# SyncE issues the refill's three Q loads ahead of the group's shift, and its K and V loads behind regrouping

## The diff under test

`load_operands` is cut in two functions. In an iteration with a refill SyncE first waits until the scores of all groups before g are done and issues the three loads of Q; then come the shift of g + 1 and regroup of g - 1; then it waits, as before, for the products with V of the groups before g, and issues the six loads of K and the load of V. The ten loads themselves are the same.

```diff
-        def load_operands(eng, b, p, loaded, begin=0, end=3):
+        def load_operands(eng, b, p, loaded):
+            load_queries(eng, b, p, loaded)
+            load_others(eng, b, p, loaded)
+
+        def load_queries(eng, b, p, loaded):
+            for blk in range(3):
                 rows = slice(QUAD * blk, QUAD * blk + 3 * DK)
                 eng.dma_start(Q[p][rows, :, :].rearrange("p h t -> p (h t)"),
                               q_parts[b, blk].rearrange("d h t -> d (h t)")[:, None, :].to_broadcast([DK, 3, NH * S])
                               ).then_inc(loaded[p], 16)
+
+        def load_others(eng, b, p, loaded):
+            for blk in range(3):
+                rows = slice(QUAD * blk, QUAD * blk + 3 * DK)
                 for n in (0, 1):
                     eng.dma_start(K[p][rows, n, :].rearrange("p (q t) -> p q t", q=T), ...)
-            if begin == 0:
-                eng.dma_start(V[p][:].rearrange("p t c -> p (t c)"), v_cols[b]).then_inc(loaded[p], 16)
+            eng.dma_start(V[p][:].rearrange("p t c -> p (t c)"), v_cols[b]).then_inc(loaded[p], 16)
...
                 for g in range(GROUPS):
                     b = g // NG + 1
+                    refill = g % NG == 0 and 2 <= b < B
+                    if refill:
+                        eng.wait_ge(score_done, START + g * T * 2)
+                        load_queries(eng, b, b % 2, batch_loaded)
                     if g + 1 < GROUPS:
                         shift(g + 1)
                     if 0 < g < GROUPS - 1:
                         regroup(g - 1)
-                    if g % NG == 0 and 2 <= b < B:
+                    if refill:
                         eng.wait_ge(pv_done, START + g * T * 2)
-                        load_operands(eng, b, b % 2, batch_loaded)
+                        load_others(eng, b, b % 2, batch_loaded)
```

More of the change, by code:

```diff
@@ L142, in adaln_block @@
         LOADS = 3 + 6 + 1
-        def load_operands(eng, b, p, loaded, begin=0, end=3):
-            for blk in range(begin, end):
+        def load_operands(eng, b, p, loaded):
[3 more added lines that the diff above has]
+            for blk in range(3):
                 rows = slice(QUAD * blk, QUAD * blk + 3 * DK)
@@ L1007, in _ @@
                 eng.wait_ge(cleared, START + 8)
-                load_operands(eng, 1, 1, batch_loaded, 0, 3)
+                load_operands(eng, 1, 1, batch_loaded)
                 eng.wait_ge(row_out, START + B)
```

## What the kernel has to compute

```python
h = _layernorm(x, axis=-1) * (1 + ca) + sa             # x is (8, 512, 128) fp32
# attention, per batch b and head h
q = (h @ Wq.T).reshape(B, S, NH, DK).transpose(0, 2, 1, 3)   # NH = 16, DK = 8
k = h @ Wk.T                                            # one head of keys
v = h @ Wv.T                                            # one head of values
dist = jnp.einsum('bhqd,bkd->bhqk', q, k) * scale
att = jnp.einsum('bhqk,bkd->bhqd', jax.nn.softmax(dist, axis=-1), v)
x = x + ga * att
h = _layernorm(x, axis=-1) * (1 + cb) + sb
# experts: the 2 best of 8 for each token, gelu(h @ w1.T + b1) @ w2.T + b2, weighted sum
x = x + gb * ffn(h)
```

## Where the time went without the edit

| what | value |
|---|---|
| time, median of 3 runs | 608.9 us (608.63 to 609.54) |
| profiled execution, time / span | 614.37 us / 612.6 us |
| PE, DVE, ACT, POOL busy, share of span | 89%, 82%, 71%, 50% |
| PE on the chain that ended last | 55% |
| DMA `Q<-max_parts` (the shift) on that chain | 3% |
| SyncE's queue at line 948 (issuing the shift) on that chain | 1% |
| loads of Q | 24, of 384 KB each |
| loads of K / of V | 48 of 24 KB / 8 of 64 KB |
| first score matmuls of group 4 (the first refill) start | 108.47 us |

### Profiler output for the unedited kernel

The page is one execution under the profiler, slowest core; times in us unless marked ns, Lnnn a source line. Parts: engine busy times, 40 slices in busy tenths (PEclk is TensorE's granted clock), DMA queues, the critical chain, the costliest instruction groups (busy, mean ns, idle before and its releaser), DMA issues.

```text
span 612.6 us, 21006 instructions
## 1 busy us (share of the span) xinstructions
PE 544.6 (89%) x7675; PEld 337.3 (55%) x7675; DVE 503.6 (82%) x1190; ACT 435.9 (71%) x724; POOL 306.5 (50%) x581
## 2 busy tenths in 40 slices
PE   2669999999999999999999999968886896999970
PEld 2222345555555545545545545425876885999960
DVE  5878999999999899899899899876564673755697
ACT  5674588889888889889888888768443432566661
POOL 2615010134475676675775766760555465455470
PEclk9888999999999999999999999989997998899995
DMA  6289500220310410401401401111322122232645
GB/s 191 64 275 353 137 8 13 52 59 10 76 42 23 103 33 24 115 23 28 112 23 27 116 18 28 28 41 42 84 71 65 57 73 74 76 86 60 202 139 176
DMA packets 54484, 49.44 MB, mean 81 GB/s; under 512 B 20224, under 2 KB 48944, under 8 KB 53664
## 3 DMA queue, kind: packets, MB, share of 16 engines
q1 hardware_dynamic: 46864, 36.89, 22.4%
q0 software_dynamic: 4320, 9.38, 4.7%
q10 hardware_dynamic: 3200, 1.84, 1.0%
HBM read 29.40 MB, written 17.10 MB: 76 GB/s over the span
## 4 chain that ended last, share of the span: by engine, by line
PE 55%; DVE 15%; POOL 6%; issue 6%; another core or an unknown queue 5%; DMA 4%; SPq 3%; ACT 3%; DVEq 1%; POOLq 0%; ACTq 0%
PE ps L1052 13%; PE ps L1068 12%; PE ps L1079 12%; DVE neg_max L1364 7%; PE ps L1162 7%; PE ps L1151 7%; DMA Q<-max_parts 3%; POOL h_sorted L812 2%; ACT parts L1291 1%; PE ps L1142 1%; PE ps L1109 1%; DVE P L286 1%; SPq L948 1%; PE ps L1116 1%
## 5 line engine op out<-in xcount | busy, mean ns | idle before, releaser
L1364 DVE TENSOR_REDUCE neg_max<-ps 128x1 f32<-128x512 f32 x512 | 322.3, 681 | 19.3 <-PE ps L1052 15.9
L1252 ACT ACTIVATE P<-ps,zero 128x1024 f32<-128x1024 f32 x256 | 280.1, 1117 | 52.5 <-PE ps L1068 45.4
L1052 PE MATMUL ps<-K,Q 128*32 128x512 bf16 x2048 | 196.4, 382 | 4.3 <-DVE neg_max L1364 3.6
L1068 PE MATMUL ps<-Q,K 128*32 128x512 bf16 x2048 | 156.5, 381 | 5.7 <-ACT P L1252 3.6
L1079 PE MATMUL ps<-P,V 128*32 128x256 f32 x2048 | 157.8, 382 | 0.5 <-ACT P L1252 0.4
L1602 POOL DMA_INDIRECT y_rows<-P,to_now x71 | 72.2, 1017 | 87.5 <-DVE P L1427 46.0
L1291 ACT ACTIVATE parts<-ps,parts 128x128 f32<-128x128 f32 x228 | 63.8, 381 | 61.0 <-remote 23.7
L1052 PEld LDWEIGHTS ps<-K,Q 128*32 128x32 bf16 x2048 | 55.0, 96 | 74.7 <-DVE neg_max L1364 28.8
L1079 PEld LDWEIGHTS ps<-P,V 128*32 128x32 f32 x2048 | 61.9, 110 | 48.7 <-issue 3.0
L1068 PEld LDWEIGHTS ps<-Q,K 128*32 128x32 bf16 x2048 | 53.9, 97 | 61.1 <-ACT P L1252 11.6
L812 POOL DMA_INDIRECT h_sorted<-diag,slot x64 | 65.8, 1028 | 33.7 <-POOL max_parts L79 16.5
(11 more groups left out here) (241 smaller groups left out, 542.9 us busy)
## 6 DMA issues: line engine op xcount, KB each, us to landing
Q<-q_parts SPq DMA_DIRECT2D x24, 384.0 KB
xs<-h_sorted SPq DMA_DIRECT2D x71, 72.0 KB
W<-w_t SPq DMA_DIRECT2D x2, 2048.0 KB, 11.0
q_parts<-parts SPq DMA_DIRECT2D x8, 384.0 KB, 3.7
Q<-y_rows SPq DMA_DIRECT2D x6, 512.0 KB
diag<-att_u SPq DMA_DIRECT2D x128, 16.0 KB
Q<-max_parts SPq DMA_DIRECT2D x96, 4.0 KB
out<-Q SPq DMA_DIRECT2D x6, 256.0 KB, 2.8
```

What stands on the lines that cost most here:

```text
L1052: ins = eng.matmul(ring_bank(*unit)[QUAD * q:QUAD * (q + 1), :], Q[buffer_of(g)][:, g % NG * G + q, at:at + QUAD], K[buffer_of(g)][:, 0, : ...
L1068: ins = eng.matmul(to, K[p][:, 1, at:at + QUAD], Q[p][:, first:first + 2, some], start=True, stop=True, tile_position=(0, QUAD * q))
L1252: nc.scalar.activation(P[s % 2][:, :, HALF * u:HALF * (u + 1)], bank(2 * u, 2).rearrange("p (j t) -> p j t", j=G), ACT.Exp, bias=zero[:], ...
L1364: eng.tensor_reduce(neg_max[g % 2][:, at:at + 1], ring_bank("maximum", g, s, j), AX.X, ALU.max, negate=True).then_inc(ring_used, 1)
```

## Forecast, written ahead of the run

The prediction took nearly gapless TensorE to bound the attention loop, so only its stops counted: 608.9 us less up to 1.7 us, of which VectorE, almost as full, may keep some, gave 607.6 us, range 606.2 to 611.5 us.

## On the chip

New time over old: 1.0072, so slower.

Six runs of each kernel give 612.71 us for the changed one (611.18 to 614.98) and 608.85 us for the one before (605.98 to 609.56). The ratio is 1.0072, with a 95% interval of 1.0043 to 1.0101: the change costs about 4 us.

What follows compares the result with a forecast made beforehand.

Steps and rivals of the forecast that it cites:

- two kinds of stop: Attention loop, TensorE at refills: waits for a shift, 1.4 us, and for the last load (V), 0.28 us; both should go.
- The 1.4 us in it that stand for the shift: Score matmuls between 110 and 260 us: three waits for a shift, 1.4 us in all, none showing after 260 us.
- The Q loads start about 8 us earlier: First refill: Q loads start shortly before 108.47 us instead of at 116.41 us, so the bytes leave the queue earlier.
- No wait for regroup or for the loads of K and V: Refill: regroup and the K and V loads were said to have time enough; SyncE's own work stays the same.
- The Q loads drain in 8 to 9 us: First refill: 1152 KB at about 135 GB/s are in near 117 us, 1.5 us before scores at 118.83 us.
- The way to a slower kernel: Q drains in, say, 11 us; each of six refills stops scores about 1 us, giving about 613 us; slower: chance 0.25.
- the shift stands behind the Q loads in the queue: First refill: the shift issued at 111.17 us stands behind three Q loads, 1152 KB; no new wait, or short ones, expected.

## Looking back

### Why the prediction was wrong

The forecast was 607.6 us, faster, with a range up to 611.5 us; measured were 612.71 us, against 608.85 us before. The main cause of the loss: at a refill the small transfers that bring the maxima of the next group (the shift) come in only when all three loads of Q are in. At the first refill the scores of the next group could go on 12.2 us after the first Q load was issued, and they were due after 11.0 us. In each of two traces four of the six refills stopped the scores in this way, for 0.3 to 1.2 us of idle matmuls. The six groups with a refill became 2.8 us longer in sum in one pair of traces and 4.6 us in another, the whole attention loop 1.9 and 3.4 us, and the time grew by 3.9 us in the first comparison. With one of the three Q loads put back behind, the same six groups were as long as before (63.7 against 63.6 us) and the time was 0.9989 of the kernel before.

- **What the refill cost before: the stops were there, the price was too high.** The prediction took two kinds of stop, for a shift and for the last load, at 1.7 us in all. The 1.4 us in it that stand for the shift count weight loads and matmuls of TensorE apart: the three entries are two stops, at 130.69 and 219.11 us, ahead of which the matmuls were idle for 0.14 and 0.22 us. With two Q loads ahead of the shift both are gone, and the six groups behind a refill took 69.7 us instead of 70.5 us. So there was about 0.7 us to gain, less than the interval of the time (0.9955 to 1.0023) can show.
- **The Q loads start about 8 us earlier: right.** They were issued at 108.24 us instead of 116.41 us, and the next shift, issued at 121.94 us, no longer stopped anything. No wait for regroup or for the loads of K and V shows in the loop, as forecast.
- **The Q loads drain in 8 to 9 us, near 117 us, which leaves 1.5 us: the step that failed.** It divided 1152 KB by 135 GB/s and counted from about the issue. The packet records of the first refill in the changed kernel, with those of its second trace and of the kernel with two loads ahead (us; the Q packets are of 16 KB, those of the shift of 64 bytes):

```
                                  changed   again    two ahead
first Q load issued                108.24   105.85    106.21
first Q packet starts              109.70   107.30    107.67
last Q packet ahead is in          118.87   116.33    113.79
last packet of the shift starts    118.96   116.45    113.88
scores of next group start         120.41   118.00    117.22 (no wait)
```

 The rate was nearly right: 1152 KB in 9.2 us is 129 GB/s. Left out were 1.5 us from the issue to the first packet, and 1.5 us from the last packet of the shift to the matmul. Together that is 12.2 us, from 108.24 to 120.41 us. Without a wait the next scores were due 10.36 us after 108.89 us, at 119.25 us. So the margin of 1.5 us was a deficit of 1.2 us. The two-load column confirms the parts: 6.1 us for two thirds of the bytes, and the last packet of the shift 3.3 us ahead of the scores, where 1.5 us are needed. The other refills differ: over the twelve of the two traces the last packet of the shift started 10.2 to 11.8 us after the first Q load was issued, and eight of them stopped the scores.
- **The way to a slower kernel was named, with 613 us, and given too little.** It needed a drain of 11 us and 1 us lost at each of six refills. At the first refill the Q packets were all in 10.6 us after the issue, but only four refills of six stopped the scores, for 2.0 and 3.7 us of idle matmuls in the two traces; that its 613 us meet the measured 612.71 us so closely is in part luck. The rows already had a warning in them: from the first Q load to the end of a whole refill 13.7 us passed, of which Q is 85% of the bytes.
- **That the shift stands behind the Q loads in the queue: right in effect, wrong as the mechanism.** With the shift issued by GpSimd in another queue the kernel was just as slow (1.0068 of the kernel before, 1.0034 to 1.0102), and the scores went on 12.4 us after the first Q load was issued. In the changed kernel itself half of the shift did not wait for Q: of its 192 packets at the first refill 96 started from 112.8 to 115.2 us, and the other 96 from 117.9 to 119.0 us. The shift waits for the engines that carry Q.

The Q loads keep eight engines busy. In the changed kernel's DMA view from 109 to 110.6 us, where the first packets of the refill start, there are just these:

```profile
DMA packets 8, 0.13 MB, mean 82 GB/s; under 512 B 0, under 2 KB 0, under 8 KB 0
```

Eight packets of 16 KB start together, and 72 of them at 0.956 us each in 9.2 us make 7.5 at a time. By the Trainium skill, "DMA: Bandwidth & Descriptors", section "Why a DMA increments its semaphore by 16 and not by 1", a DMA is split over the largest number of engines up to 16 that divides the slowest dimension of both sides; here these are 24 partitions and 8 rows of q, so eight, and the trace agrees with its eight packets. The same page's section "Issuing engines are not separate DMA queues" says that DMAs issued by different engines run on the same 16 DMA engines, and that issuing on several engines saves only the time of the issue; the run with GpSimd's queue agrees, at 1.0068. A Q load spread over all 16 engines was not run, so that this would bring the shift in time stays open.

### What to carry to other kernels

Before a large load is moved ahead of a small transfer, count three terms against the moment the small one is needed: from the issue to the first packet (here 1.5 us), the bytes at the rate of the engines that this load really uses (here 9.2 us, on eight), and from the last packet to the instruction that waits (here 1.5 us). When the sum is near the time there is, move part of the load: two thirds of it cost nothing measurable here, all of it about 4 us. Issuing the small transfer from another queue did not help here, as half of its engines were busy with the large load. And before a wait in a list is priced, see whether weight loads and matmuls both stand in it: here 1.7 us of listed waits were worth about 0.7 us.

### What the runs showed of the hardware that was not expected

- Small DMAs in GpSimd's queue, issued while eight engines carried 16 KB packets of SyncE's queue, had half of their completion writes within 2.7 us of the first issue (111.60 to 114.3 us) and the other half only when the large packets ended, at 117.2 to 118.3 us.
- With regroup put behind the Q loads, TensorE went 3.6 us without a matmul; its granted clock was then 0.50 for 2 us and 0.69 over the next 2 us, and the group became 4.8 us longer (16.7 against 11.9 us). In the changed kernel, whose first wait at a refill was 1.0 us of idle TensorE, a window of 2 us right behind the wait has the full clock:

```profile
120.00:122.00 2.00, 1.59 (x32) 0.87 (x36) 0.99 (x4) 0.87 (x1) 0.91 (x4) 1.00 0.24 56
```
